# Moving the two-joint pass of the first convolution from the last place to the first

## The chip, the cores and the metric

The kernel runs on one core of a Trainium2 chip. The time is the device time of one execution in microseconds. The core has five engines that run side by side and meet through semaphores: TensorE (PE) multiplies matrices into PSUM, VectorE (DVE), ScalarE (ACT) and GpSimd (POOL) work on elements, SyncE (SP) issues the DMA transfers.

## What is computed

One block of a graph network over skeletons, in float32: 48 samples, 256 channels, 128 time steps, 17 joints.

```python
xm = x.mean(axis=2)                                   # x: (48, 256, 128, 17)
def subset(Ai, c1w, c1b, c2w, c2b, c3w, c3b, rw, rb): # three of them
    inp = conv1x1(rw, rb, x)
    x1 = einsum('rc,ncv->nrv', c1w, xm) + c1b[:, None]
    x2 = einsum('rc,ncv->nrv', c2w, xm) + c2b[:, None]
    m = tanh(x1[:, :, :, None] - x2[:, :, None, :])
    Af = (einsum('or,nruv->nouv', c3w, m) + c3b[:, None, None]) * alpha[0] + Ai[None, None]
    return einsum('ncuv,nctv->nctu', Af, inp)
y = relu(gbn_s * sum_of_subsets + gbn_b + x)
# out: two branches relu(conv1x1(y)) -> temporal convolution of 5 taps (dilation 1 and 2),
#      one branch relu(conv1x1(y)) -> max pool over 3 time steps, one plain conv1x1(y)
return relu(concatenate(outs, axis=1) + x)
```

## The kernel before

Every engine has its own program, written out by hand. Samples overlap: in step n the first convolution of sample n + 1, the graph of sample n and the branches of samples n and n - 1 run side by side. A step is a row of 36 slots q (NU), and tables such as S3H_AT, ADD_AT, YL_AT say in which slot each engine does what; slots of 36 and over belong to the next step. The steps of samples 2 to 43 stand in a loop whose body is three steps, so the engines jump back once in three steps.

The first convolution (`inp`, weights rw) is cut by joints into six chunks k, each a pair (first joint, number of joints) of the table VCH, and each chunk into six units b (three subsets by two halves of the 256 channels). Slot q does unit q: chunk q // 6, block q % 6. A unit is six matmuls (`three`, L780 to L782, twice): float32 is multiplied as high x high, high x low and low x high part, with 128 columns per joint. It goes into one of two PSUM banks `ps_inp` (q % 2), so unit q waits until unit q - 2 has been copied out, with the bias, to the buffer `inp` (`take_s1`): by VectorE (L654) for the units in DVE_UNITS (0, 1, 4, ..., 29, 32, 35), by ScalarE (L461) for the others. SyncE then writes the rows of a chunk to a scratch tensor in HBM, and reads them back turned for the graph in slots 4 to 21 of the next step.

Ahead of a chunk ScalarE rounds its part of x (`x_high`, L452) and GpSimd takes the rest (`x_low`, L405). XH_AT and XL_AT put x_high of chunk 0 in slot 32 and x_low of chunk 0 in slot 34 of the step before, both of chunk 1 in slots 0 and 1. The first unit of a chunk waits for x_low.

In slots 28 to 49 (that is, up to slot 13 of the next step) the graph's result, in eight pieces k of 16 time steps, is turned (L685), x is added (`z+x`, L692), ScalarE takes the relu (`y_high`, L497), VectorE the rest (`y_low`, L697), and TensorE makes two passes over the piece (`ps_h`, `ps_m`, L780 to L782). ScalarE takes h from ps_h (L509), VectorE rounds it (L704), GpSimd takes its rest (L423). In VectorE's program the copy of unit 32 is followed by y_low 0, z+x 1, the turn of piece 2, z+x 2, h_high 0, the copy of unit 35, the plain branch, the copy of unit 0, y_low 1 and y_low 2.

The lines that set the chunks:

```python
VPC = 3
VCH = [(v0, min(VPC, V - v0)) for v0 in range(0, V, VPC)]
NV3 = len(VCH)
...
XH_AT = (32, 0, 6, 14, 19, 25)
XL_AT = (34, 1, 12, 14, 24, 31)
...
DVE_UNITS = (0, 1, 4, 8, 13, 18, 22, 25, 26, 29, 32, 35)
```

Of the kernel before, what the change touches and what calls it, by code (L numbers as in the profile page):

```python
# [13 lines left out]
V = 17  # L14
# [15 lines left out]


VPC = 3
VCH = [(v0, min(VPC, V - v0)) for v0 in range(0, V, VPC)]
NV3 = len(VCH)
XW = VPC * T
NU = NV3 * BLK
# [75 lines left out]
def some(count):  # L112
    return not isinstance(count, int) or count > 0
# [11 lines left out]
def build(nc, x, rw, c12, c3, atop, ind, w3, w2, rows_in, vecs_in, out):  # L125
# [5 lines left out]
    with ctx:  # L131
# [142 lines left out]
        def by_joint(r, k):  # L274
            v0, vs = VCH[k]
            return xb[r][:, :, :].rearrange("c b (t v) -> c b v t", v=V)[:, :, v0:v0 + vs, :]

        def chunk(buf, k):
            vs = VCH[k][1]
            return buf[:, :, 0:vs * T].rearrange("c b (v t) -> c b v t", t=T)  # L280

        def staged(k, b):
            vs = VCH[k][1]
            return stage[k % 2][:, b // SUB, 0:SUB * vs, :].rearrange("c (v s) t -> c s v t", s=SUB)[:, b % SUB]

        def opens_half(q, units):

            return not any(p // SUB == q // SUB for p in units if p < q)
# [20 lines left out]
        def _(sp):  # L309
# [5 lines left out]
            def write_inp(n, r, k, cb):  # L315
                v0, vs = VCH[k]

                sp.wait_ge(s1_taken[0], n * (NU // 2) + 3 * k + 2 + cb)
                sp.wait_ge(s1_taken[1], n * (NU // 2) + 3 * k + 1 + 2 * cb)
                rows = slice(HB * cb + SUB * v0, HB * cb + SUB * (v0 + vs))  # L320
                sp.dma_start(iscr[r, rows, :, :].rearrange("k c t -> c k t"),
                             stage[k % 2][:, cb, 0:SUB * vs, :]).then_inc(inp_written[k % 2][cb], 16)
# [121 lines left out]
        def _(act):  # L444
# [9 lines left out]
            def take_s1(n, q):  # L454
                k, b = q // BLK, q % BLK
                vs = VCH[k][1]
                if opens_half(q, ACT_UNITS) and some(n * (16 * NV3 // 2) + 16 * (k // 2)):
# [503 lines left out]
```

## Time and profile before

| | us |
|---|---|
| median of 3 runs | 3798.03 (3789.03 to 3802.08) |
| the profiled execution | 3804.38 |
| its span, first to last instruction | 3802.6 |
| TensorE busy, matmuls | 3600.9 (95%) |
| TensorE busy, weight loads | 3304.1 (87%) |
| VectorE busy | 2784.4 (73%) |
| ScalarE busy | 2528.6 (66%) |
| GpSimd busy | 1325.1 (35%) |

The mean granted clock of TensorE is 0.983 of its full speed. The page is the profile of one execution. Matmuls are pipelined, so a matmul of 0.34 us starts 0.17 us behind the one before it and a busy share near 100% does not mean the engine's peak; starts are the safer reading. An idle time in brackets is that of the engine just before the instruction, with what ended it; "issue" means that the profile shows nothing that the engine waited for. Where a timeline merges two instructions in a row it says x2 and gives their common length.

### The profile page before, as it was taken

To read this page: it belongs to the slowest core of one execution; us is meant where nothing else is said; L and a number is where in the kernel's file an instruction comes from. 1 tells how busy PE (TensorE), PEld (TensorE's weight loads), DVE (VectorE), ACT (ScalarE), POOL (GpSimd) and SP (SyncE) were. 2 spreads that over 40 slices of the span, in tenths; PEclk is the share of its full clock that TensorE was granted. 3 is DMA by queue.
4 is the path that set the end of the run, shared out by engine and by line. 5 is a ranking of instruction groups with operands and counts; after the bars stand their busy time and mean duration, and the time that the engine had idled before them with its cause. 6 is when DMAs were issued, how large, how long until landed. Compare 5 with 4: busy or idle time off the path is not lost.

```text
span 3802.6 us, 113936 instructions
## 1 busy us (share of the span) xinstructions
PE 3600.9 (95%) x45792; PEld 3304.1 (87%) x45792; DVE 2784.4 (73%) x4591; ACT 2528.6 (66%) x4705; POOL 1325.1 (35%) x1012
## 2 busy tenths in 40 slices
PE   5999999999999999999999999999999999999996
PEld 5888898898888888898888888888889898888885
DVE  3678777786677777776677767767678777777777
ACT  3667676676666766676676666667667666766664
POOL 2343334333333334333333333333433333333431
PEclk9999999999999999999999999999999999999997
DMA  7887788788877888788877888778878787788872
GB/s 242 266 264 245 251 277 261 230 264 253 262 252 233 261 261 263 234 264 266 258 243 249 262 262 257 234 238 270 264 243 253 243 280 248 237 259 273 265 230 103
DMA packets 928622, 952.65 MB, mean 251 GB/s; under 512 B 20294, under 2 KB 657195, under 8 KB 928048
## 3 DMA queue, kind: packets, MB, share of 16 engines
q1 hardware_dynamic: 928048, 944.72, 78.6%
q8 instruction: 394, 6.46, 0.7%
q14 instruction: 180, 1.47, 0.1%
HBM read 511.71 MB, written 432.93 MB: 248 GB/s over the span
## 4 chain that ended last, share of the span: by engine, by line
issue 61%; POOL 23%; PE 10%; DVE 2%; DMA 1%; ACT 1%; POOLq 1%; DVEq 0%; ACTq 0%
POOL x_low L405 10%; POOL x_sum L418 9%; POOL h_low L423 4%; PE ps_inp L780 2%; PE ps_inp L782 2%; PE ps_inp L781 2%; PE ps_tr L816 1%; DMA inpT<-inp_by_row 1%; PE ps_c L838 1%; PE ps_tr L838 1%; PE ps_c L780 1%; PE ps_c L781 1%; PE ps_c L782 1%; ACT x_high L452 0%; DMA x<-in_x 0%
## 5 line engine op out<-in xcount | busy, mean ns | idle before, releaser
L780 PE MATMUL ps_inp<-x_high,rw_high 128*128 128x384 f32 (+1 forms) x3456 | 1191.4, 345 | 104.5 <-POOL x_low L405 48.8
L461 ACT ACTIVATE inp<-ps_inp,derived 128x384 f32<-128x384 f32 (+1 forms) x1152 | 634.7, 559 | 808.6 <-PE ps_inp L782 805.9
L781 PE MATMUL ps_inp<-x_low,rw_high 128*128 128x384 f32 (+1 forms) x3456 | 1140.3, 330 | 0.0
L782 PE MATMUL ps_inp<-x_high,rw_low 128*128 128x384 f32 (+1 forms) x3456 | 1139.9, 330 | 0.2 <-issue 0.2
L405 POOL TENSOR_TENSOR x_low<-x,x_high 128x768 fp32r<-128x768 f32 (+1 forms) x288 | 627.2, 2178 | 837.1 <-ACT x_high L452 837.0
L780 PEld LDWEIGHTS ps_inp<-x_high,rw_high 128*128 128x128 f32 x3456 | 656.3, 190 | 191.2 <-issue 134.9
L423 POOL TENSOR_TENSOR h_low<-h,h_high 128x272 fp32r<-128x272 f32 x384 | 257.7, 671 | 1616.2 <-DVE h_high L704 1616.2
L781 PEld LDWEIGHTS ps_inp<-x_low,rw_high 128*128 128x128 f32 x3456 | 657.8, 190 | 0.0
L782 PEld LDWEIGHTS ps_inp<-x_high,rw_low 128*128 128x128 f32 x3456 | 656.5, 190 | 0.0
L509 ACT ACTIVATE h<-ps_h,derived 64x136 f32<-64x136 f32 x1536 | 564.5, 367 | 114.1 <-PE ps_h L782 98.4
L654 DVE TENSOR_SCALAR inp<-ps_inp,derived 128x384 f32<-128x384 f32 (+1 forms) x576 | 342.3, 594 | 356.2 <-PE ps_inp L782 351.7
L739 DVE TENSOR_TENSOR x<-ps_c,x 64x374 f32<-64x374 f32 (+1 forms) x576 | 307.4, 534 | 318.7 <-PE ps_c L782 310.4
L685 DVE STREAM_TRANSPOSE z<-yT 128x512 f32<-128x512 f32 x768 | 497.5, 685 | 1.8 <-DVE yT L671 0.2
L452 ACT ACTIVATE x_high<-x 128x768 fp32r<-128x768 f32 (+1 forms) x288 | 435.3, 1512 | 53.9 <-issue 25.5
L418 POOL TENSOR_TENSOR x_sum<-x_sum,x 128x544 f32<-128x544 f32 x288 | 391.1, 1358 | 11.6
L697 DVE SCALAR_TENSOR_TENSOR y_low<-z,y_high 128x544 fp32r<-128x544 f32 x384 | 312.9, 835 | 0.8 <-ACT y_high L497 0.7
L692 DVE TENSOR_TENSOR z<-z,x 128x544 f32<-128x544 f32 x384 | 307.0, 820 | 4.9
L780 PE MATMUL ps_c<-h_high,w_high 128*128 128x374 f32 (+1 forms) x864 | 292.3, 338 | 7.9 <-POOL h_low L423 7.1
L782 PE MATMUL ps_c<-h_high,w_low 128*128 128x374 f32 (+1 forms) x864 | 288.0, 333 | 5.1 <-issue 4.8
L781 PE MATMUL ps_c<-h_low,w_high 128*128 128x374 f32 (+1 forms) x864 | 287.2, 332 | 0.0
L838 PE MATMUL ps_c<-inpT,top 52*17 52x128 f32 x12288 | 233.0, 275 | 42.8 <-issue 37.9
L497 ACT ACTIVATE y_high<-z 128x544 fp32r<-128x544 f32 x384 | 246.7, 663 | 27.5 <-PE ps_m L782 12.7
(66 smaller groups left out, 5840.5 us busy)
## 6 DMA issues: line engine op xcount, KB each, us to landing
inpT<-inp_by_row SPq DMA_DIRECT2D x384, 1024.0 KB, 8.9
inp_by_row<-inp SPq DMA_DIRECT2D x480, 576.0 KB, 5.6
x<-in_x SPq DMA_DIRECT2D x96, 748.0 KB, 8.6
out<-x SPq DMA_DIRECT2D x96, 748.0 KB, 5.1
inp_by_row<-inp SPq DMA_DIRECT2D x96, 384.0 KB, 3.4
x<-in_x SPq DMA_DIRECT2D x48, 680.0 KB, 4.8
out<-x SPq DMA_DIRECT2D x48, 680.0 KB, 3.8
inp_by_row<-yT SPq DMA_DIRECT2D x6, 832.0 KB, 8.4
```

The costliest lines, as they stand in the source:

```text
L405: nc.gpsimd.tensor_tensor(chunk(xl[k % 2], k), by_joint(r, k), chunk(xh[k % 2], k).bitcast(F32), ALU.subtract).then_inc(xl_ready, 1)
L418: nc.gpsimd.tensor_tensor(acc[:, :, :], first, xb[r][:, :, (i + 1) * ACC:(i + 2) * ACC], ALU.add).then_inc(acc_step, 1)
L423: nc.gpsimd.tensor_tensor(hl[:, :, h_cols(k)], hf[k % 2][:, :, :], hh[:, :, h_cols(k)].bitcast(F32), ALU.subtract).then_inc(hl_ready, 1)
L452: nc.scalar.activation(chunk(xh[k % 2], k), by_joint(r, k), ACT.Copy).then_inc(xh_ready, 1)
L461: nc.scalar.activation(staged(k, b), ps_s[q % 2][:, 0:vs * T].rearrange("c (v t) -> c v t", t=T), ACT.Identity, bias=der[:, D_IN + b:D_IN ...
L509: ins = nc.scalar.activation(in_rows(hf[k % 2][e * CH:(e + 1) * CH, br, :], br), steps_of(ps_h[rows, 0:YW], br, e), ACT.Relu, bias=der[row ...
L654: nc.vector.tensor_scalar(staged(k, b), ps_s[q % 2][:, 0:vs * T].rearrange("c (v t) -> c v t", t=T), der[:, D_IN + b:D_IN + b + 1], None, ...
L685: ins = nc.vector.transpose(z[k % 2][:, cb, :, :], yT[:, cb, k * TS:(k + 1) * TS, :])
L697: nc.vector.scalar_tensor_tensor(yl[k % 2][:, :, :].rearrange("c b (t u) -> c (b t) u", u=V), z[k % 2][:, :, :, 0:V].rearrange("c b t u -> ...
L780: nc.tensor.matmul(out, w[0], a[0], start=first, stop=False)
L781: nc.tensor.matmul(out, w[0], a[1], start=False, stop=False)
L782: return nc.tensor.matmul(out, w[1], a[0], start=False, stop=last)
```

## The change

The list of chunks starts at V % VPC - VPC = -1 and clips: before, the chunks are joints 0-2, 3-5, 6-8, 9-11, 12-14 and 15-16; now 0-1, 2-4, 5-7, 8-10, 11-13 and 14-16. The number of chunks, units, instructions, slots and semaphore steps is the same; chunk 0 (units 0 to 5, x_high 0, x_low 0) has two joints and chunk 5 three.

```diff
 VPC = 3
-VCH = [(v0, min(VPC, V - v0)) for v0 in range(0, V, VPC)]
+VCH = [(max(v0, 0), min(VPC, v0 + VPC)) for v0 in range(V % VPC - VPC, V, VPC)]
 NV3 = len(VCH)
```

VectorE from the turn of piece 1 (slot 30) into the next step (`inp` is a unit's copy out of PSUM, with partitions x joints x time; `z<-z,x` is z+x). Before:

```order
L685 STREAM_TRANSPOSE z<-yT 128x512 x2
L654 TENSOR_SCALAR inp<-ps_inp,derived 128x2x128
L697 SCALAR_TENSOR_TENSOR y_low<-z,y_high 128x544
L692 TENSOR_TENSOR z<-z,x 128x32x17
L685 STREAM_TRANSPOSE z<-yT 128x512 x2
L692 TENSOR_TENSOR z<-z,x 128x32x17
L704 CAST h_high<-h 128x2x136
L654 TENSOR_SCALAR inp<-ps_inp,derived 128x2x128
L708 TENSOR_TENSOR x<-ps_m,x 64x272
L654 TENSOR_SCALAR inp<-ps_inp,derived 128x3x128
L697 SCALAR_TENSOR_TENSOR y_low<-z,y_high 128x544 x2
```

Now:

```order
L685 STREAM_TRANSPOSE z<-yT 128x512 x2
L654 TENSOR_SCALAR inp<-ps_inp,derived 128x3x128
L697 SCALAR_TENSOR_TENSOR y_low<-z,y_high 128x544
L692 TENSOR_TENSOR z<-z,x 128x32x17
L685 STREAM_TRANSPOSE z<-yT 128x512 x2
L692 TENSOR_TENSOR z<-z,x 128x32x17
L704 CAST h_high<-h 128x2x136
L654 TENSOR_SCALAR inp<-ps_inp,derived 128x3x128
L708 TENSOR_TENSOR x<-ps_m,x 64x272
L654 TENSOR_SCALAR inp<-ps_inp,derived 128x2x128
L697 SCALAR_TENSOR_TENSOR y_low<-z,y_high 128x544 x2
```

No instruction has moved; the copies of units 32 and 35 have three joints and the copy of unit 0 has two.

ScalarE from the tanh in slot 28 to the first h (x_high is rounded for chunk 0 of the sample after the next). Before:

```order
L488 ACTIVATE tanh_blocks<-x_sum,derived 32x17x17 x3
L461 ACTIVATE inp<-ps_inp,derived 128x2x128
L497 ACTIVATE y_high<-z 128x544
L461 ACTIVATE inp<-ps_inp,derived 128x2x128
L452 ACTIVATE x_high<-x 128x768
L461 ACTIVATE inp<-ps_inp,derived 128x2x128 x2
L509 ACTIVATE h<-ps_h,derived 64x136 x4
```

Now:

```order
L488 ACTIVATE tanh_blocks<-x_sum,derived 32x17x17 x3
L461 ACTIVATE inp<-ps_inp,derived 128x3x128
L497 ACTIVATE y_high<-z 128x544
L461 ACTIVATE inp<-ps_inp,derived 128x3x128
L452 ACTIVATE x_high<-x 128x2x256
L461 ACTIVATE inp<-ps_inp,derived 128x3x128 x2
L509 ACTIVATE h<-ps_h,derived 64x136 x4
```

The four copies around x_high have three joints instead of two, x_high two instead of three.

## Rows read from the trace of the kernel before

**Rows 1.** Waits of all engines: who waited for whom, us in total, times, longest us.

```profile
PE ps_inp L780 <- POOL x_low L405: 48.8, 36, 33.9
...
PE ps_inp L780 <- issue: 33.3, 13, 3.3
...
ACT x_high L452 <- DMA x<-in_x: 12.2, 23, 1.8
```

**Rows 2.** Groups by line and shape: count | busy us, mean ns | idle before.

```profile
L452 ACT ACTIVATE x_high<-x 128x768 fp32r<-128x768 f32 x240 | 381.3, 1589 | 53.9 <-issue 25.5 <-DVE derived L630 15.5 <-DMA x<-in_x 12.2
L697 DVE SCALAR_TENSOR_TENSOR y_low<-z,y_high 128x544 fp32r<-128x544 f32 x384 | 312.9, 835 | 0.8 <-ACT y_high L497 0.7
...
L405 POOL TENSOR_TENSOR x_low<-x,x_high 128x512 fp32r<-128x512 f32 x48 | 74.6, 1555 | 0.1
...
L452 ACT ACTIVATE x_high<-x 128x512 fp32r<-128x512 f32 x48 | 54.0, 1124 | 0.0
```

**Rows 3.** Timeline, TensorE, a free pass: start us, us, instruction [idle before <-releaser].

```profile
1981.91 0.28 PE L780 MATMUL ps_inp<-x_high,rw_high 128*128 128x256 f32 x1
...
1983.11 0.39 PE L780 MATMUL ps_inp<-x_high,rw_high 128*128 128x256 f32 x1 [0.32 <-DVE inp L654]
...
1988.11 0.28 PE L780 MATMUL ps_inp<-x_high,rw_high 128*128 128x256 f32 x1
...
1998.75 0.34 PE L780 MATMUL ps_inp<-x_high,rw_high 128*128 128x384 f32 x1
...
1999.79 0.34 PE L780 MATMUL ps_inp<-x_high,rw_high 128*128 128x384 f32 x1
...
2003.73 0.44 PE L780 MATMUL ps_inp<-x_high,rw_high 128*128 128x384 f32 x1
```

**Rows 4.** Timeline, VectorE, then GpSimd, in the same pass.

```profile
1985.18 0.48 DVE L654 TENSOR_SCALAR inp<-ps_inp,derived 128x256 f32<-128x256 f32 x1 [0.91 <-PE ps_inp L782]
...
1986.22 0.72 DVE L692 TENSOR_TENSOR z<-z,x 128x544 f32<-128x544 f32 x1
...
1988.18 1.44 DVE L692 TENSOR_TENSOR z<-z,x 128x544 f32<-128x544 f32 x1
...
1990.74 0.62 DVE L654 TENSOR_SCALAR inp<-ps_inp,derived 128x384 f32<-128x384 f32 x1
1991.27 1.35 DVE L697 SCALAR_TENSOR_TENSOR y_low<-z,y_high 128x544 fp32r<-128x544 f32 x2
...
1986.62 2.42 POOL L405 TENSOR_TENSOR x_low<-x,x_high 128x768 fp32r<-128x768 f32 x1 [8.21 <-ACT x_high L452]
...
1991.92 2.82 POOL L405 TENSOR_TENSOR x_low<-x,x_high 128x768 fp32r<-128x768 f32 x1 [1.33 <-ACT x_high L452]
```

**Rows 5.** Timeline, TensorE, VectorE, then GpSimd, in a held pass.

```profile
1287.81 0.28 PE L780 MATMUL ps_inp<-x_high,rw_high 128*128 128x256 f32 x1
...
1307.31 0.36 PE L780 MATMUL ps_h<-y_high,w_high 128*128 128x272 f32 x1
...
1310.30 0.44 PE L780 MATMUL ps_inp<-x_high,rw_high 128*128 128x384 f32 x1
...
1294.09 1.75 DVE L692 TENSOR_TENSOR z<-z,x 128x544 f32<-128x544 f32 x1
...
1297.49 3.41 DVE L697 SCALAR_TENSOR_TENSOR y_low<-z,y_high 128x544 fp32r<-128x544 f32 x2
...
1298.08 2.23 POOL L405 TENSOR_TENSOR x_low<-x,x_high 128x768 fp32r<-128x768 f32 x1 [1.28 <-ACT x_high L452]
```

**Rows 6.** Timeline, TensorE, VectorE, then GpSimd, behind a jump of the loop.

```profile
1603.94 0.44 PE L780 MATMUL ps_inp<-x_high,rw_high 128*128 128x384 f32 x1 [2.16 <-issue]
...
1610.40 0.34 PE L780 MATMUL ps_inp<-x_high,rw_high 128*128 128x384 f32 x1
...
1606.41 3.37 DVE L697 SCALAR_TENSOR_TENSOR y_low<-z,y_high 128x544 fp32r<-128x544 f32 x2
...
1606.86 2.34 POOL L405 TENSOR_TENSOR x_low<-x,x_high 128x768 fp32r<-128x768 f32 x1 [3.49 <-ACT x_high L452]
```

## The prediction

> **What bounds the kernel now.** I read the waits of all engines first, then the groups by shape, then the timelines of the stretch where one sample's first convolution hands over to the next one's (units 30 to 35, then 0 to 6). TensorE is the engine with hardly any idle time; apart from the start (33.9 us of the 48.8), its waits for x_low come to 14.9 us in 35 pieces, and 13 waits of up to 3.3 us ended with "issue", once per jump back of the loop [rows 1]. That looks like a kernel that only its matmuls bound. The timelines say more. From unit 30 to unit 35 TensorE takes 1988.11 - 1981.91 = 6.20 us [rows 3]. A unit of three joints has a pace of 1.04 (unit 3 to unit 4), so one of two joints 0.70 by its columns, and the two passes over y between them 1.50 (12 x 272 columns against 6 x 384). Five units and these make 5.00: 1.20 us are stalls on copies out of PSUM, the first of them plain to see (unit 31, 0.32 idle until VectorE's copy). So in this stretch, and until unit 6, TensorE runs at the pace of VectorE and ScalarE, which have the transposes, z+x, y_high, y_low and h there.
>
> The second thing to see is how VectorE and GpSimd meet. z+x and y_low take 0.72, but the z+x at 1988.18 took 1.44, and ended 0.58 after x_low (1986.62 + 2.42 = 1989.04) [rows 4]. In another pass two y_low took 3.41 instead of 1.35; the second would have started 0.64 after the first, at 1298.13, x_low had started at 1298.08 and ended at 1300.31, and y_low ended 0.59 behind it [rows 4, 5]. So one waits for the other. In the pass of rows 4 y_low asked at 1991.91 and x_low at 1991.92, and y_low went first. Who asks first has it, even if an earlier y_low still runs: in rows 6 x_low asked at 1606.86, 0.19 before the second y_low, and held it up. I call a pass **free** when the second y_low goes first and **held** when x_low does. From unit 30 to unit 6 a free one takes 2003.73 - 1981.91 = 21.82, a held one 1310.30 - 1287.81 = 22.49 [rows 3, 5]. By the mean of y_low (835 against 715 ns, x384, 46 us at 2.06 each) about 22 of 46 are held [rows 2].
>
> **The change, part by part.** No work is added. 36 matmuls per sample get 128 columns less at units 0 to 5 and 36 get 128 more at units 30 to 35: 0.34 us less or more per unit. The passes over y, the topologies and the graph stay where they are.
>
> *Start.* x_high 0 is shorter by 1589 - 1124 = 465 ns, x_low 0 by 2.23 - 1.56 = 0.67 [rows 2, 5]; TensorE waits for both at the start: -1.1 us, once.
>
> *Units 30 to 35.* Unit 31 starts where it did (VectorE's copy of unit 29 is the same). Unit 32 starts 0.10 later: ScalarE's copy of unit 30 has a third more columns; VectorE's takes 0.62 against 0.48 so, and I take as much or a little less, 0.11, for ScalarE's [rows 4]. From there the units' own pace rules: 1.20 + 1.17 + 3 x 1.05 + 1.50 = 7.02 to unit 35, +0.82 over before. Of the 2.0 us that six longer units cost, the stalls take in about 1.2 with unit 35's. The wait for x_low before unit 0 goes too. If nothing else happened, units 0 to 5 would give 2.04 back, and a free pass would come to 21.82 + 0.82 - 2.04 - 0.2 = 20.4, say 20.5: a gain of 1.3. But two things on VectorE move.
>
> *First meeting.* VectorE's copy of unit 32 starts 0.10 + 0.34 later and is 0.14 longer [rows 4]: y_low 0 and the z+x after it come 0.58 later, z+x at 1986.22 + 0.58 = 1986.80. ScalarE's x_high 0 starts 0.22 later (two longer copies ahead of it) and is 0.465 shorter, so x_low 0 asks at 1986.62 - 0.24 = 1986.38. Before, z+x was 0.40 ahead of x_low; now it is 0.42 behind, while y_low 0 runs. x_low then begins at about 1986.75, lasts 1.56, and z+x ends 0.58 after it, at 1988.88 instead of 1986.94. The z+x for y 2 starts 1.94 later, at 1990.12, is no longer held (0.72) and ends at 1990.84, against 1989.62: VectorE is 1.22 us later.
>
> *Second meeting.* In the held pass x_low 1 starts 2.24 after that z+x ends (1294.09 + 1.75 = 1295.84 to 1298.08), over y_high and x_high on ScalarE, and y_low 2 asks 2.29 after it [rows 5]. VectorE's list in between has the same sum as before, one copy 0.14 longer, one 0.14 shorter. So 1993.08 against 1993.13: x_low first, by 0.05. y_low 2 ends 2.82 after x_low's start, at 1995.90. From there it is 1307.31 - 1300.90 = 6.41 to the third pass over y on TensorE in the held pass, where TensorE waited 0.14 for it; less the 0.14 of one shorter copy this gives 2002.17. To unit 6 it was 2.99 and is now 2.65: 2004.82. The stretch takes **22.91**, against 21.82 (free) and 22.49 (held), mean 22.16: +0.75 per pass, and the whole gift of the short units is spent in waiting.
>
> *Passes where x arrives late.* x_high 0 waits for the load of x in 23 passes, 12.2 us in all, up to 1.8 [rows 1]. Where this wait is over 0.22 + 0.42 = 0.64, x_low 0 asks behind z+x and neither meeting goes wrong: about 20.5, against 22.8 before (held, and some wait for x_low). By the mean of 0.53 I take 5 such passes, each -2.2.
>
> *Passes with a jump.* There the instructions come slowly for TensorE: from unit 0 to unit 2 it is 1610.40 - 1603.94 = 6.46 [rows 6], with or without y_low held. Units 0 and 1 give nothing, units 2 to 5 give 1.36, the last chunk costs 0.82, and the wait at the jump covers VectorE's delay: -0.5 each; bounds +0.8 (the slow supply lasts) and -1.2.
>
> *DMA.* Chunk 5's rows are written with half as much again, chunk 0's with a third less, in all the same; the reads behind them are due only at unit 11. I cost this at nothing: eleven units with the passes over y and the topologies between them cover the longer last write.
>
> **Sum.** 46 passes, 13 of them with a jump. 28 x 0.75 = +21; 5 x -2.2 = -11; 13 x -0.5 = -6.5; start -1.1: +2.4, so 3804.4 + 2.4 = 3806.8 on the profiled execution, which lies 6.4 above the median of 3798.0; that gives 3800 to 3801 for the median. About 11 us (0.3%) is what a measurement of this kernel can tell from no change.
>
> The Trainium skill ("SBUF — State Buffer", section "SBUF: two separate sides") says that VectorE with two SBUF inputs and GpSimd contend for one port pair, an exclusive lock, and that the one that starts first has it "for the whole instruction". By this rule x_low 0, which asks while y_low 0 holds the pair and before z+x, comes next, and the sum is the one above; rows 4 to 6 agree, with 0.58 to 0.59 from x_low's end to the end of the held instruction.
>
> **Rivals.**
> 1. *z+x goes first* at the first meeting: VectorE has its next instruction queued, and the case of rows 6 has x_low asking only near the end of y_low, not 0.4 ahead of z+x. Then no pass is held: 28 x (20.5 - 22.16) = -46, with the other terms -65: **3733**. Against it: the order of asking decided every case I looked at.
> 2. *Only the second meeting goes the other way*, y_low 2 first: 0.05 us decide, and 0.06 the other way was a free pass. It gives back at most 2.06 and I take 1.7, as TensorE is then at its own pace: 21.2, so 28 x -0.95 = -27, in all -46: **3752**.
> 3. *Slower: x is never late.* A pass that is held longer leaves the loads more time, so x_high 0 finds x in place in all 33 passes: 33 x 0.75 = +25, less 7.6: +17, **3815**. It decides from 3 late passes fewer than I take; if the jump passes also get nothing back (13 x 0.8), up to +34. For it: a load's wait is counted from ScalarE's arrival, and ScalarE arrives 0.22 later. Against it: the loads are issued behind work of TensorE at units 21 to 25, which shifts along.
>
> **How the numbers follow.** My sum 0.37 (own range 3790 to 3812); rival 1 0.20; rival 2 0.17; rival 3 0.20; 0.06 for the rest, two thirds of it faster. Faster by over 0.3%: 0.20 + 0.17 + 0.04 = 0.41; slower: 0.20 + 0.02 = 0.22; within: 0.37. The range leaves out half of rival 1 below and the upper half of rival 3: 3740 to 3825.
>
> **What would show it.** Right: the z+x after y_low 0 takes about 2.0 us instead of 0.72 in most passes; the second y_low is held in nearly all ordinary passes (mean of y_low near 0.87 or more); ScalarE's x_high 0 is never what TensorE's unit 0 waits for; units 31 to 33 follow at 1.04; TensorE idles before the third pass over y by 1 us or more. Wrong: all z+x at 0.72, or the mean of y_low near 0.72, which would make it rival 1; held z+x with free y_low is rival 2.

## The result, and the profile after

The changed kernel takes 3762.6 us (median of 5 runs, 3750.0 to 3775.3), the kernel before 3798.0 beside it: a ratio of 0.9893, 95% interval 0.9872 to 0.9915. The change is a gain of 1.1%, well outside the 0.3% that I took for no change. The forecast was 3801, "no change", with a range of 3740 to 3825. The profiled execution took 3775.3 us with a span of 3773.5 (3804.4 and 3802.6 before), so the two traces differ by 29.1 us, close to the 35 of the medians. The kernel before ran again beside each group of experiments, on other chips, with medians of 3799 to 3809, so I compare by ratios.

The page's first part after the change, busy time by engine:

```profile
PE 3576.0 (95%) x45792; PEld 3301.4 (87%) x45792; DVE 2777.7 (74%) x4591; ACT 2539.8 (67%) x4705; POOL 1325.1 (35%) x1012
```

The waits of the changed kernel, as in [rows 1] (who waited for whom, us in total, times, longest):

```profile
PE ps_inp L780 <- POOL x_low L405: 33.3, 2, 32.8
PE ps_inp L780 <- issue: 29.3, 13, 2.7
...
PE ps_h L780 <- ACT h L509: 24.3, 19, 2.1
PE ps_h L780 <- DVE y_low L697: 21.8, 27, 4.9
...
ACT x_high L452 <- DMA x<-in_x: 21.4, 26, 2.0
```

The two `ps_h` waits of the kernel before:

```profile
PE ps_h L780 <- DVE y_low L697: 13.7, 7, 4.9
PE ps_h L780 <- ACT h L509: 4.7, 7, 2.1
```

TensorE hardly waits for x_low any more outside the start (48.8 in 36 waits in [rows 1], now 33.3 in 2, 32.8 of it one wait). In its place it waits longer for h and y_low in front of the passes over y. And ScalarE's waits for the load of x went from 12.2 us to 21.4: that is the line which the forecast got wrong.

The groups by shape, as in [rows 2]:

```profile
L405 POOL TENSOR_TENSOR x_low<-x,x_high 128x768 fp32r<-128x768 f32 x240 | 545.3, 2272 | 402.9 <-ACT x_high L452 402.7
...
L697 DVE SCALAR_TENSOR_TENSOR y_low<-z,y_high 128x544 fp32r<-128x544 f32 x384 | 307.7, 821 | 0.8 <-ACT y_high L497 0.7
L692 DVE TENSOR_TENSOR z<-z,x 128x544 f32<-128x544 f32 x384 | 303.3, 810 | 4.9
L405 POOL TENSOR_TENSOR x_low<-x,x_high 128x512 fp32r<-128x512 f32 x48 | 80.9, 1684 | 418.5 <-ACT x_high L452 418.5
```

The mean of y_low fell from 835 to 821 ns, where the forecast wanted near 870. So the held case is far from being in every pass: by the lengths of the instructions a y_low is held in 20 of the 46 passes (23 before).

### A long pass and a short one

A pass is the stretch from unit 30 of a step to unit 6 of the next; the 33 without a jump of the loop I call ordinary. After the change they come in two kinds: 12 are **long** (22.93 to 22.99 us, mean 22.96) and 21 **short** (20.6 to 21.4, mean 20.86); the kernel before had 22.20 in the mean. (The expectations below count only 26 of the 33, with 10 of the long ones.) A long one on TensorE, against [rows 3, 5] (start, us, instruction):

```profile
1747.13 0.34 PE L780 MATMUL ps_inp<-x_high,rw_high 128*128 128x384 f32 x1
...
1754.26 0.34 PE L780 MATMUL ps_inp<-x_high,rw_high 128*128 128x384 f32 x1
...
1767.42 0.36 PE L780 MATMUL ps_h<-y_high,w_high 128*128 128x272 f32 x1 [1.42 <-ACT h L509]
...
1770.07 0.44 PE L780 MATMUL ps_inp<-x_high,rw_high 128*128 128x384 f32 x1
```

Unit 30 to unit 35 takes 7.13 (forecast 7.02), unit 30 to unit 6 takes 22.94 (forecast 22.91). In the same pass VectorE, and then GpSimd:

```profile
1752.04 2.08 DVE L692 TENSOR_TENSOR z<-z,x 128x544 f32<-128x544 f32 x1
...
1755.36 0.73 DVE L692 TENSOR_TENSOR z<-z,x 128x544 f32<-128x544 f32 x1
...
1757.73 3.41 DVE L697 SCALAR_TENSOR_TENSOR y_low<-z,y_high 128x544 fp32r<-128x544 f32 x2
```

```profile
1751.61 1.92 POOL L405 TENSOR_TENSOR x_low<-x,x_high 128x512 fp32r<-128x512 f32 x1 [7.24 <-ACT x_high L452]
...
1758.33 2.23 POOL L405 TENSOR_TENSOR x_low<-x,x_high 128x768 fp32r<-128x768 f32 x1 [1.28 <-ACT x_high L452]
```

Both meetings go as the forecast said. x_low 0 ends at 1753.53, the z+x behind y_low 0 ends 0.59 later and took 2.08 instead of 0.72. x_low 1 starts just before the second y_low would, and the two y_low take 3.41.

Now a short pass. TensorE (units 30 and 6), ScalarE, VectorE and GpSimd:

```profile
1060.31 0.34 PE L780 MATMUL ps_inp<-x_high,rw_high 128*128 128x384 f32 x1
...
1081.00 0.44 PE L780 MATMUL ps_inp<-x_high,rw_high 128*128 128x384 f32 x1
```

```profile
1063.11 0.57 ACT L461 ACTIVATE inp<-ps_inp,derived 128x384 f32<-128x384 f32 x1
1064.37 1.14 ACT L452 ACTIVATE x_high<-x 128x512 fp32r<-128x512 f32 x1 [0.69 <-DMA x<-in_x]
```

```profile
1065.24 0.72 DVE L692 TENSOR_TENSOR z<-z,x 128x544 f32<-128x544 f32 x1
...
1070.30 1.35 DVE L697 SCALAR_TENSOR_TENSOR y_low<-z,y_high 128x544 fp32r<-128x544 f32 x2
```

```profile
1065.59 1.79 POOL L405 TENSOR_TENSOR x_low<-x,x_high 128x512 fp32r<-128x512 f32 x1 [8.03 <-ACT x_high L452]
...
1071.34 2.42 POOL L405 TENSOR_TENSOR x_low<-x,x_high 128x768 fp32r<-128x768 f32 x1 [1.72 <-ACT x_high L452]
```

x_high 0 waits 0.69 for x. x_low 0 so asks at 1065.59, when z+x (1065.24) has begun; y_low 2 asks before x_low 1. Neither of these is held, and unit 6 comes 20.69 after unit 30. In all 12 long passes x_high 0 starts 3.66 or less behind unit 30. In 18 of the 21 short ones it starts 3.89 or more behind, as x is late. The other three are the first pass and the last two. There x is on time (3.25, 3.29 and 3.42), z+x is held, but y_low 2 goes ahead of x_low 1, and they take 21.34 to 21.37:

```profile
3508.91 2.07 DVE L692 TENSOR_TENSOR z<-z,x 128x544 f32<-128x544 f32 x1
...
3514.61 1.35 DVE L697 SCALAR_TENSOR_TENSOR y_low<-z,y_high 128x544 fp32r<-128x544 f32 x2
```

The forecast's bound was 0.64 of waiting in the kernel before, of which 0.22 are ScalarE's later arrival; in the pass of [rows 3] x_high 0 started 3.02 behind unit 30 without a wait, so the bound is 3.02 + 0.64 = 3.66. The trace above has no pass between 3.66 and 3.89; in experiment 2 below z+x is held up to 3.62 and free from 3.68.

So mechanism and bound hold, and the sizes nearly. What doesn't hold is how often x is late. Look at what is ahead of the load: x_high 5 and then outA 2 on ScalarE (L523, the relu of the third window of a finished sample, in place in x's buffer), then the store of that window (store 2, L345) and the load of a new x into it (load 2, L312). ScalarE in a pass before, and after in the short pass above:

```profile
1974.55 1.13 ACT L452 ACTIVATE x_high<-x 128x512 fp32r<-128x512 f32 x1
1975.58 0.85 ACT L523 ACTIVATE x<-x,derived 128x680 f32<-128x680 f32 x1
```

```profile
1052.98 1.58 ACT L452 ACTIVATE x_high<-x 128x768 fp32r<-128x768 f32 x1
1054.47 0.85 ACT L523 ACTIVATE x<-x,derived 128x680 f32<-128x680 f32 x1
```

SyncE's issues in those passes, before and after (the load goes out only when the store has landed):

```profile
1976.46 0.38 SPq L345 DMA_DIRECT2D out<-x  x1
1979.92 0.37 SPq L312 DMA_DIRECT2D x<-in_x  x1
```

```profile
1055.34 0.38 SPq L345 DMA_DIRECT2D out<-x  x1
1059.06 0.37 SPq L312 DMA_DIRECT2D x<-in_x  x1
```

Unit 30 stands at 1981.91 before and 1060.31 after: outA 2 ended 5.48 ahead of it and ends 4.99 ahead now, and the load went out 1.99 ahead and goes out 1.25 ahead. x_high 5 has the third joint now and is 0.45 us longer, and it stands on ScalarE ahead of outA 2. That is the suspect: the change itself makes x late. (In the kernel before, 5 of the 33 ordinary passes had x_high 0 start later than 3.66.)

The last piece is the pass behind a jump, against [rows 6]:

```profile
1605.91 0.45 PE L780 MATMUL ps_inp<-x_high,rw_high 128*128 128x256 f32 x1 [2.05 <-issue]
...
1611.67 0.28 PE L780 MATMUL ps_inp<-x_high,rw_high 128*128 128x256 f32 x1
```

Unit 0 to unit 2 takes 5.76 here, against 6.46, and over the 13 such passes 5.50 in the mean against 6.49. The single values lie at levels: before, 2 passes at 4.90 and 4.94, 6 at 6.44 to 6.48, 5 at 6.7 to 7.6; after, 4 at 4.22 to 4.23, 5 at 5.71 to 5.76, 4 at 6.0 to 7.2. So both lower levels fell by 0.7, which is what two shorter units are worth, and two passes more are at the fast one. Why a pass is at one level or another these traces don't show.

The account of the 29.1 us between the traces: 33 ordinary passes from 22.20 to 21.62 us, 19 less; 13 jump passes from 25.83 to 24.64, 15 less; units 6 to 30 of all 46 steps from 2481.6 to 2486.1, 4.5 more; the two ends 1 more. The 4.5 lie within what this part varies by among the experiments with the same chunks as the change (2472.4 to 2488.4).

### The profile page after: what moved, and what is told of

Read it like the earlier page. It is cut to its first block, busy times and chain, and to the rows that moved or that the text cites. A ratio compares the mean times of both kernels' runs of the same rounds, so it can differ in the third digit from the quotient of the medians.

```text
span 3773.5 us, 113936 instructions
## 1 busy us (share of the span) xinstructions
PE 3576.0 (95%) x45792; PEld 3301.4 (87%) x45792; DVE 2777.7 (74%) x4591; ACT 2539.8 (67%) x4705; POOL 1325.1 (35%) x1012
## 3 DMA queue, kind: packets, MB, share of 16 engines
q8 instruction: 394, 6.46, 0.6%
## 4 chain that ended last, share of the span: by engine, by line
PE 83%; DVE 8%; issue 5%; DMA 1%; ACT 1%; SPq 1%; POOL 0%; DVEq 0%; ACTq 0%; POOLq 0%
PE ps_inp L780 15%; PE ps_inp L782 13%; PE ps_inp L781 13%; PE ps_tr L838 5%; PE ps_c L838 5%; PE ps_tr L816 4%; PE ps_c L780 4%; PE ps_c L782 4%; PE ps_c L781 4%; PE ps_h L780 3%; PE ps_m L780 3%; PE ps_m L782 2%; PE ps_m L781 2%; PE ps_h L782 2%; PE ps_h L781 2%
## 5 line engine op out<-in xcount | busy, mean ns | idle before, releaser
L780 PE MATMUL ps_inp<-x_high,rw_high 128*128 128x384 f32 (+1 forms) x3456 | 1181.9, 342 | 67.8 <-POOL x_low L405 33.3
L461 ACT ACTIVATE inp<-ps_inp,derived 128x384 f32<-128x384 f32 (+1 forms) x1152 | 643.6, 565 | 779.5 <-PE ps_inp L782 772.6
L452 ACT ACTIVATE x_high<-x 128x768 fp32r<-128x768 f32 (+1 forms) x288 | 436.1, 1514 | 69.2 <-issue 21.6
L780 PE MATMUL ps_h<-y_high,w_high 128*128 128x272 f32 x768 | 236.8, 308 | 46.3 <-ACT h L509 24.3
```

The costliest lines, as they stand in the source:

```text
L452: nc.scalar.activation(chunk(xh[k % 2], k), by_joint(r, k), ACT.Copy).then_inc(xh_ready, 1)
L461: nc.scalar.activation(staged(k, b), ps_s[q % 2][:, 0:vs * T].rearrange("c (v t) -> c v t", t=T), ACT.Identity, bias=der[:, D_IN + b:D_IN ...
L780: nc.tensor.matmul(out, w[0], a[0], start=first, stop=False)
```

## Experiments

Theory A: in this stretch time is lost where x_low meets z+x and y_low; the change makes both meetings go wrong when x is early and none when it is late, and it makes x late itself, through x_high 5. Its rivals are named in each expectation.

### 1. Undo the 0.5 us ahead of outA 2, alone

```diff
-nc.scalar.activation(chunk(xh[k % 2], k), by_joint(r, k), ACT.Copy).then_inc(xh_ready, 1)
+part = (slice(None), slice(None), slice(0, min(VCH[k][1], 2 if k == 5 else VPC)))
+nc.scalar.activation(chunk(xh[k % 2], k)[part], by_joint(r, k)[part], ACT.Copy).then_inc(xh_ready, 1)
```

> The changed kernel with x_high of the last chunk cut to two of its three joints (the third joint's conversion is left out), so that on ScalarE outA 2 behind it ends again 5.5 us before unit 30, as in the kernel before, and everything else keeps its place. This undoes exactly the 0.5 us that the longer x_high 5 puts ahead of outA 2, store 2 and the last load. Theory A, in full (these 0.5 us are the whole cause of the late x): x_high 0 starts late in about 5 to 8 of 26 ordinary passes, 18 or more take 22.9 us, 3785 us or more. Theory A, in part (they are half of it; that store 2 took a microsecond longer in every third sample has another cause, which stays): the samples with the slow store stay late, the others fall back: 11 to 15 passes at 22.9 us, 3768 to 3780 us. Theory B (the 0.5 us have no part in it): 3763 us within 8, 10 passes at 22.9 us.

This was the last run; the times of the others were known when it was forecast.

Measured: 3783.7 us, ratio 0.9943 (0.9920 to 0.9966), against 0.9893 for the change. Its x_high 5 falls under the two-joint shape; groups and the wait for x:

```profile
L698 DVE SCALAR_TENSOR_TENSOR y_low<-z,y_high 128x544 fp32r<-128x544 f32 x384 | 325.3, 867 | 0.8 <-ACT y_high L498 0.7
```

```profile
ACT x_high L453 <- DMA x<-in_x: 8.1, 16, 1.0
```

22 of the 33 ordinary passes are long, against 12 (20 against 10 of the 26 that the expectation counts), and x_high 0 starts later than 3.66 in 8, against 18. The wait for x is 8.1 us, and y_low's mean 867. In every third sample of the changed kernel store 2 also took 4.8 us in the mean to land instead of 3.7, and the load went out 0.17 before unit 30 instead of 1.71; here it takes 3.8 again (load 1.64 before), so this too followed from the 0.5 us ahead of it. By the passes and the store this is theory A in full: these 0.5 us are the cause of the late x. By the time it is less clear: 3783.7 us is just short of 3785, and the kernel before took 3809 beside it, so that the ratio is what theory A in part would give. The difference isn't in the ordinary passes. What is left, 0.57% or some 21 us under the kernel before, is what the change does without late x: 33 ordinary passes at 22.25 in the mean (22.20 before), 13 jump passes at 24.49 (25.83 before).

### 2. x_high 5 behind outA 2

```diff
-XH_AT = (32, 0, 6, 14, 19, 25)
+XH_AT = (32, 0, 6, 14, 19, 26)
```

> The changed kernel with the last chunk's x_high put one slot later (slot 26), so that on ScalarE it stands behind outA 2 of unit 25 and no longer ahead of it. Nothing is left out. Theory A (the loads: the longer x_high 5 holds outA 2 by 0.5 us, so store 2 and the load behind it, and so x comes late enough in 16 of 26 ordinary passes): outA 2 ends again some 5.5 us before unit 30 and not 5.0, load 2 lands 0.5 us earlier or more, most ordinary passes meet both held places and take 22.9 us instead of 21.6 in the mean; 10 to 16 passes times 2.2 us, so 3785 to 3798 us, a ratio to the kernel before of 0.996 to 1.000. Theory B (the late passes have another cause, such as the chunks' own order): no change from the changed kernel, 3763 us within 8, ratio 0.989. Theory C (x_high 5, later by a slot, comes late for its unit of the convolution): a new wait of TensorE in units 0 to 1, up to 1 us in 26 passes, 3770 to 3790 us with the late passes as they were.

Measured: 3791.4 us, ratio 0.9964 (0.9944 to 0.9984).

```profile
ACT x_high L452 <- DMA x<-in_x: 7.9, 14, 1.7
```

Taking ScalarE's work out of outA 2's way, which looks like a plain improvement, costs the changed kernel 0.7%. outA 2 now ends 6.5 ahead of unit 30, 21 of 33 ordinary passes are long. TensorE's waits for x_low are the same 33.3 us in 2 as with the change alone (theory C would have shown there). Store 2 took up to 6.5 us to land when issued this early. The load went out 2.0 us earlier in every third sample, the one with the slow store, and only 0.1 to 0.3 earlier in the others.

### 3. A short x_low 0, without and with the early load

```diff
-def x_low(n, r, k):
+def x_low(n, r, k, js=VPC, ts=T):
...
+    part = (slice(None), slice(None), slice(0, min(js, VCH[k][1])), slice(0, ts))
...
-        x_low(n + 2, before(r), 0)
+        x_low(n + 2, before(r), 0, 1, 8)
```

> The changed kernel with x_low of chunk 0 in the loop cut to one joint and 8 time steps, for all samples but the first: that part of the computation is left out, and the instruction on GpSimd is short wherever it falls. Theory A (what an ordinary pass loses are the two meetings of x_low with VectorE's additions in units 31 to 35): with a short x_low 0 neither the addition of unit 31 nor that of unit 33 is held, so the 10 ordinary passes of 22.9 us take 20.6 to 21.2 us: 10 times 2 us and the start of the jump passes, 13 times up to 0.5, so 3735 to 3745 us, ratio 0.984. Theory B (the short stretches are due to x's lateness itself, the held additions cost nothing): 3763 within 8.

> Both edits at once: x_low of chunk 0 cut to one joint and 8 time steps for all samples but the first (that part is left out), and x_high 5 behind outA 2. Theory A: the earlier loads cost time only through the meetings with x_low 0; with it short there is nothing to meet, so this kernel is within 8 us of the one with the short x_low 0 alone, about 3740 us. Theory C (x_high 5 a slot later makes a wait of its own): it is slower than the one with the short x_low 0 alone by as much as moving x_high 5 costs the changed kernel.

Measured: 3742.2 us, ratio 0.9836 (0.9811 to 0.9861), and with x_high 5 behind outA 2 3726.7 us, ratio 0.9800 (0.9775 to 0.9825). The groups of the first:

```profile
L698 DVE SCALAR_TENSOR_TENSOR y_low<-z,y_high 128x544 fp32r<-128x544 f32 x384 | 291.5, 779 | 0.4 <-ACT y_high L498 0.3
L693 DVE TENSOR_TENSOR z<-z,x 128x544 f32<-128x544 f32 x384 | 266.3, 714 | 4.9
...
L406 POOL TENSOR_TENSOR x_low<-x,x_high 128x16 fp32r<-128x16 f32 x47 | 19.3, 411 | 392.4 <-ACT x_high L453 392.4
```

No z+x is held (714 ns), no ordinary pass is long, all 33 take 20.6 to 21.6 us, mean 20.75, whether x_high 0 starts 3.2 or 5.6 behind unit 30. This separates the two: lateness gives nothing by itself, it only steers who meets whom. And the same move of x_high 5 that cost 29 us in experiment 2 gains 15 here (0.36% by the ratios). That is more than the 8 us within which theory A expected no change; of the 9.8 us between the two traces 3 stand in the ordinary stretches (20.65 instead of 20.75) and 7 in the rest of the step, where I haven't followed them.

### 4. x_high 0 at a fixed, late place

```diff
-XH_AT = (32, 0, 6, 14, 19, 25)
+XH_AT = (33, 0, 6, 14, 19, 25)
```

> The changed kernel with x_high 0 of the next sample put behind the copy of unit 33 on ScalarE instead of unit 32's, so that it starts about 5 us after unit 30 in every pass, whenever x lands. Nothing is left out. Theory A (a late start is what makes the short pass): x_low 0 then begins behind the addition of unit 31 and y_low 2 goes ahead of x_low 1 in all ordinary passes: 10 passes fall from 22.9 us to 21.3, about 16 us together, and with the jump passes a few us either way: 3740 to 3755 us, ratio 0.987. Theory B (the start of x_high 0 isn't what decides, or the later chunk 0 makes unit 0 wait for it): 3763 or more; unit 0 waits for ps_inp's x_low 0 for up to 1 us more in 39 passes, so up to 3800.

> The changed kernel with both places on ScalarE moved: x_high 0 behind the copy of unit 33, x_high 5 behind outA 2. Nothing is left out. Theory A (with the start of x_high 0 set by the copy of unit 33 the loads' landing no longer decides the passes): moving x_high 5, which cost the changed kernel 29 us, costs nothing here; ordinary passes stay at 20.9 us, and the steps between gain as they did with the short x_low (about 10 us), 3730 to 3745 us. Theory B (x_high 5 behind outA 2 costs by itself): some 29 us above the one with x_high 0 in slot 33 alone, 3772 us.

Measured: 3743.1 us, ratio 0.9837 (0.9810 to 0.9864); with x_high 5 in slot 26 as well 3739.0 us, ratio 0.9821 (0.9791 to 0.9852). x_high 0 starts 5.3 behind unit 30 in every pass and each of the 33 ordinary passes takes 20.9 to 21.1 us. No computation is left out here. Moving x_high 5 no longer costs anything. Groups of the first:

```profile
L692 DVE TENSOR_TENSOR z<-z,x 128x544 f32<-128x544 f32 x384 | 312.5, 834 | 4.9
L697 DVE SCALAR_TENSOR_TENSOR y_low<-z,y_high 128x544 fp32r<-128x544 f32 x384 | 274.9, 736 | 0.8 <-ACT y_high L497 0.7
```

The y_low are free (736). z+x is not (834): x_low 0 still holds a z+x for about 1 us per pass ((834 - 714) x 384 / 46), but a later one, and only 0.3 us of that reaches TensorE (20.95 against 20.65 in experiment 3).

### 5. The load itself later, in both kernels

```diff
-LOAD_AT = (12, 21, 25)
+LOAD_AT = (12, 21, 27)
```

> The changed kernel with the load of the third window asked for behind unit 27's instructions on SP's queue and no longer behind unit 25's: x of the samples it carries lands later. Nothing is left out. Theory A (late x keeps both meetings from going wrong): the 10 ordinary passes of 22.9 us fall to 20.6 to 21.3, some 15 to 20 us together, so 3743 to 3752 us, a ratio to the kernel before of 0.985 to 0.988. Theory D (the later load overshoots: x_high 0 and x_low 0 come so late that unit 0 waits for its x): 3763 to 3790 us.

> The kernel before (the two-joint chunk last) with the load of the third window asked for behind unit 27 in place of unit 25. Nothing is left out. Theory A (lateness pays through the meetings of the chunk order of the changed kernel; in the kernel before, only the second meeting depends on it and is worth 0.7 us): at most 14 passes go from 22.5 to 21.8 us, 0 to 10 us gained, 3789 to 3799 us. Theory E (it is the late loads as such that gain, and the chunk order counts for nothing): the gain of the change appears here too, about 3763 us.

Measured: on the changed kernel 3734.7 us, ratio 0.9820 (0.9790 to 0.9850); on the kernel before 3794.5 us, ratio 0.9969 (0.9949 to 0.9988). Of the changed kernel with this:

```profile
L697 DVE SCALAR_TENSOR_TENSOR y_low<-z,y_high 128x544 fp32r<-128x544 f32 x384 | 298.0, 796 | 0.8 <-ACT y_high L497 0.7
L692 DVE TENSOR_TENSOR z<-z,x 128x544 f32<-128x544 f32 x384 | 281.1, 752 | 4.9
```

```profile
ACT x_high L452 <- DMA x<-in_x: 31.6, 41, 1.7
```

ScalarE waits for x 41 times, 31.6 us in all, and the kernel is 0.7% faster than the change alone: 2 long passes are left. It is 8 us faster than theory A had: of the 42 us between the two traces 23 stand in the ordinary passes (20.92 instead of 21.62), 3 in the jump passes, 12 in units 6 to 30 and 4 at the two ends; these last 16 I haven't followed. On the kernel before the edit hardly moved the landing of x (by 0 to 0.4 us on average, ScalarE's wait for x is 13.5 us against 12.2), so that run says little on what late x is worth there. The next one does.

### 6. The same two edits of ScalarE's order on the kernel before

> The kernel before (two-joint chunk last) with x_high 0 put behind the copy of unit 33, the edit that gave the changed kernel 20 us. Nothing is left out. Theory A (a late chunk 0 pays only where chunk 0 is short and the units ahead of it are long): x_low 0 with three joints ends some 2 us later, about 9.2 us after unit 30, when unit 0 is due at 7.2, so TensorE waits for it; z+x isn't held any more, which gives some of it back: 33 passes times 0.5 to 2.0 us, 3815 to 3865 us. Theory E (late is good for either order): some 20 us less than the kernel before, 3780 us.

> The kernel before with x_high 5 (two joints there) put behind outA 2 on ScalarE, the edit that cost the changed kernel 29 us. Nothing is left out. Theory A (this edit costs only through the two meetings that the change makes): in the kernel before z+x goes ahead of x_low 0 whether x lands earlier or not, so within 8 us of the kernel before, 3793 to 3808 us. Theory B (x_high 5 behind outA 2 costs by itself, in units 0 to 1): 3815 us or more.

Measured: x_high 0 in slot 33, 3834.5 us, ratio 1.0083 (1.0061 to 1.0106); x_high 5 in slot 26, 3790.7 us, ratio 0.9980 (0.9964 to 0.9996). The second gains 0.2%, some 8 us, which is the edge of what theory A allowed and under the 0.3% that I take for no change. Of the first:

```profile
PE ps_inp L780 <- POOL x_low L405: 96.2, 40, 33.9
```

```profile
L692 DVE TENSOR_TENSOR z<-z,x 128x544 f32<-128x544 f32 x384 | 353.1, 940 | 4.9
```

| edit | kernel before | with the change |
| --- | --- | --- |
| none | 1 | 0.9893 |
| x_high 0 in slot 33 | 1.0083 | 0.9837 |
| x_high 5 in slot 26 | 0.9980 | 0.9964 |

Each edit has opposite signs on the two kernels, though the 0.2% of x_high 5 on the kernel before is too small to build on; what is clear is that the 0.7% it costs the changed kernel is absent there. With the two-joint chunk last, a late x_high 0 makes TensorE wait for the long x_low 0 (96.2 us of x_low waits against 48.8); with it first these waits stay at 34.5 us.

### 7. Both late edits together

```diff
-LOAD_AT = (12, 21, 25)
-XH_AT = (32, 0, 6, 14, 19, 25)
+LOAD_AT = (12, 21, 27)
+XH_AT = (33, 0, 6, 14, 19, 25)
```

> The changed kernel with the load of the third window behind unit 27 and x_high 0 behind the copy of unit 33. Nothing is left out. Theory A (either edit alone already takes both held places away; nothing is left for the second): 20.9 us per ordinary pass, 3730 to 3742 us, within 8 us of either alone. If the two gain apart from each other, the sum would be 28 and 20 us: about 3715 us. If the later load then makes x_high 0 itself late and unit 0 wait: 3750 or more.

Measured: 3735.1 us, ratio 0.9829 (0.9797 to 0.9860), the same as either alone: they take away the same loss.

### 8. The two-joint chunk in the second place

```diff
-VCH = [(v0, min(VPC, V - v0)) for v0 in range(0, V, VPC)]
+VCH = [(0, 3), (3, 2), (5, 3), (8, 3), (11, 3), (14, 3)]
```

> The kernel with the two-joint chunk in the second place: joints 0 to 2 first, then 3 and 4, then the passes of three joints. Nothing is left out. Theory F (what gains is that the last chunk, whose x_high stands ahead of outA 2, is long and the loads land later, and that unit 6 comes early where chunk 1 is short): x_low 0 has three joints and y_low 2 meets a short x_low 1: ordinary stretches of 22.7 us up to unit 6, 2.0 us less in the units 6 to 11, against 22.2 and nothing in the kernel before: 26 to 39 passes times 0.5 to 1.5, so 3733 to 3785 us. Theory G (it is chunk 0 being short that gains): no gain over the kernel before, 3790 to 3800 us.

Measured: 3756.2 us, ratio 0.9863 (0.9832 to 0.9894), in the middle of theory F. (The edit is against the kernel before.)

```profile
L697 DVE SCALAR_TENSOR_TENSOR y_low<-z,y_high 128x544 fp32r<-128x544 f32 x384 | 358.6, 954 | 0.8 <-ACT y_high L497 0.7
```

All 33 ordinary stretches are long here (22.6 to 24.3, mean 22.93), but the rest of the 46 steps falls from 2481.6 to 2403.9 us, 1.7 per step, of the 2.04 that six shorter units are worth. Here the short units fall where TensorE runs at its own pace, and pay nearly in full; in the first place, in an ordinary pass, they fall where VectorE and ScalarE set it.

## Why the prediction was wrong

Point by point, by its own steps:

- *The ordinary stretch, both meetings wrong: 22.91.* Measured 22.96 in the mean of the 12 such passes. Right, with the held z+x (2.08; the sum had it begin at 1986.80 and end at 1988.88, so 2.08) and the 1 us and more that TensorE idles before the third pass over y (1.42). Here the trace bears out the rule of the Trainium skill ("SBUF — State Buffer", section "SBUF: two separate sides") as far as it says that who starts first keeps the port pair for the whole instruction. That the one which asks first comes next, while an earlier instruction still runs, rests on this case's passes: x_low 0 went ahead of z+x in each of the 20 where it asked first, one of them shown above.
- *Late passes: about 20.5, late above a wait of 0.64.* The 18 late ones took 20.78 in the mean, 15 of them 20.6 to 20.8; the boundary lies between 3.66 (the change) and 3.68 (experiment 2) behind unit 30, forecast 3.66. Right, with the size 0.3 too low.
- *"By the mean of 0.53 I take 5 such passes".* **This is the step that failed.** In 18 of 33 x was late. I took the landing of x as the kernel before had it (there 5 of 33 are past the bound), and shifted only ScalarE's arrival at the wait. But the change touches what stands ahead of the load: x_high 5 longer by 0.45 us, ahead of outA 2, ahead of store 2, ahead of the load. I had costed x_high 0's shortening and left out the other end of the same edit. Experiment 1, which undoes those 0.5 us alone, turns 12 long passes of 33 into 22 and takes back 0.50 of the 1.07%.
- *Rival 3, "x is never late"*, with the argument that the loads are issued behind TensorE's work, which shifts along. The chain runs through ScalarE instead, and it didn't shift along.
- *Jump passes: "Units 0 and 1 give nothing", −0.5 each.* **The second step that failed.** I went by the pass of [rows 6] (6.46) and took the slow supply for a fixed time. It isn't: the passes at that level went to 5.71 to 5.76, so the two units give their 0.7 there too, and with two more passes at the fast level unit 0 to unit 2 went from 6.49 to 5.50 in the mean. A jump pass gives 1.19, at the bound of −1.2 that I had put: 13 × 0.7 = 9 us of the error. In experiment 1, where x is mostly on time again, it is 1.34 each, and this nearly alone makes the ratio of 0.9943. So with x on time as I had assumed, the change would still have gained more than the 0.3% that I took for no change.
- *Start −1.1.* The longest wait for x_low fell from 33.9 to 32.8. Right.
- *Rivals 1 and 2.* z+x does go first in most passes, as rival 1 had it, but for another reason: x_low 0 asks later there. Where it asked first it went first, as in the long pass above. Rival 2, a held z+x with a free y_low 2, came true in the first ordinary pass and the last two, at 21.36 in the mean, forecast 21.2.

Put together: the forecast of +10 us on 33 ordinary passes came out at −19, that of −6.5 on 13 jump passes at −15, and 5 us went back elsewhere: 3775 instead of 3807 on the profiled execution. That 3762.6 lies inside the range is luck: the range reached so low for the sake of rivals 1 and 2, and neither of them is the cause.

## What to carry to other kernels

Where an edit makes one end of a rotation shorter, it makes the other end longer: list every instruction that changes length and follow what is queued behind it on its engine, here a store and a load, as far as the next place where they are waited for. Where the order in which two engines ask for a shared resource decides the time, a few tenths of a microsecond upstream can move it by half a per cent (here 0.45 us of x_high 5, 0.5%), and the number to forecast is the share of passes on each side of the boundary, not the price of one. And such a share can be fixed: one slot in an order table gave 0.6 to 0.7% more than the change did by itself, be it that the arrival is the same in every pass (x_high 0 in slot 33) or late in most (the load behind unit 27), at 3735 to 3743 us the fastest complete kernels here.

## What the hardware showed that I had not expected

- How long a store takes to land goes with when it is issued among the others: out<-x of 680 KB in every third sample landed after 3.7 to 3.8 us in the mean when issued 5.5 before unit 30 (the kernel before, experiment 1), after 4.8 when issued 5.0 before (the change), and in single cases up to 6.5 when issued 6.5 before (experiment 2). The time of issue isn't all of it: in experiment 4, issued 5.0 before as well, it took 4.4. Which transfer it then meets I haven't shown.
- An addition on VectorE that is held by GpSimd ends 0.59 us after GpSimd's recorded end (1753.53 to 1754.12), as in [rows 4, 5], also where the GpSimd instruction is shorter by a third. So z+x of 0.72 us took 2.08.
- The same one-slot move of x_high 5 gained 0.2% before the change (too little to be told from nothing), cost 0.7% after it, and gained 0.4% once x_low 0 was short.
